# A decoder layer on one core: products that wait by chunk, normalised tokens written by ACT, bias row added by VectorE, context weights split two steps later

### What is the reference?

```python
D, H, DFF = (512, 16, 2048)
# memory: encoder layer over ctx (2, 77, 512), attention and feed-forward
y = tgt                                            # x, (2, 2048, 512)
yn = _ln(y, dec_n1_s, dec_n1_b)
y = y + _mha(yn, yn, dec_sa_in_w, dec_sa_in_b, dec_sa_out_w, dec_sa_out_b, sb)   # causal, relative bias
y = y + _mha(_ln(y, dec_n2_s, dec_n2_b), memory, dec_ca_in_w, dec_ca_in_b, dec_ca_out_w, dec_ca_out_b, cb)
h = _ln(y, dec_n3_s, dec_n3_b)
y = y + (jax.nn.relu(h @ dec_ff1_w.T + dec_ff1_b) @ dec_ff2_w.T + dec_ff2_b)
```

### What does the change do?

Four things. (1) In the projection stage, ACT takes the root of the first group's variance before it waits for the parameter columns, and the very first product waits for the low half chunk by chunk instead of for all four; the last three single steps of the first row maxima move up by one product. (2) In the output stage the normalised tokens are written by ACT (`centre`: scale by rstd, bias of minus mean times rstd, which VectorE computes into `shift`), the first query product of each group waits by chunk, and the scaling and the low halves are made two chunks ahead of the third and two ahead of the fourth query product. (3) There the bias row is added by VectorE in the residual loop; GpSimd no longer does it. (4) In cross-attention GpSimd loads and splits each weight piece two steps later.

```diff
@@ product @@
-def product(pe, out, terms):
+def product(pe, out, terms, arrived=lambda c: None):
     n = 3 * len(terms)
     k = 0
-    for (sh, sl), (mh, ml) in terms:
+    for c, ((sh, sl), (mh, ml)) in enumerate(terms):
+        arrived(c)
         for s, m in ((sh, mh), (sh, ml), (sl, mh)):
             last = pe.matmul(out, s, m, start=(k == 0), stop=(k == n - 1))
             k += 1
@@ Norm.normalise (VectorE) @@
         dve.reciprocal(self.rstd[:], self.std[:]).then_inc(s["rstd"], 1)
+        if self.shift is not None:
+            dve.wait_ge(s["rstd"], 2 * g.n + 1)
+            waits(dve, s["normed"], TT * g)
+            dve.scalar_tensor_tensor(self.shift[:], self.mv[:, :, 0], -1.0, self.rstd[:], ALU.mult, ALU.mult).then_inc(s["rstd"], 1)
+            return
@@ Norm @@
+    def centre(self, act, g, x):
+        s = self.s
+        act.wait_ge(s["rstd"], 2 * g.n + 2)
+        waits(act, s["turned"], KC * g)
+        for i in range(TT):
+            act.activation(self.xn[:, i, :], x[:, i, :], ACT.Identity, bias=self.shift[:, i:i + 1],
+                           scale=self.rstd[:, i:i + 1]).then_inc(s["normed"], 1)
+    def chunk_ready(self, pe, g, c):
+        pe.wait_ge(self.s["low"], KC * g + c + 2)
@@ project @@
-FIRST_AT = {88: (0, 1), 89: (2, 3), 90: (4, 5), 91: (6, 7), 92: (8, 9), 93: (10,), 94: (11,), 95: (12,)}
+FIRST_AT = {88: (0, 1), 89: (2, 3), 90: (4, 5), 91: (6, 7), 92: (8, 9), 93: (10, 11), 94: (12,)}
...
-                norm.wait_ready(pe, g)
+                if i:
+                    norm.wait_ready(pe, g)
...
-                    product(pe, ring[p % NR][:], terms).then_inc(s["mm"], 1)
+                    if p == 0:
+                        product(pe, ring[0][:], terms, lambda c: norm.chunk_ready(pe, group(0), c)).then_inc(s["mm"], 1)
+                    else:
+                        product(pe, ring[p % NR][:], terms).then_inc(s["mm"], 1)
...
+            norm.root(act, group(0))
             act.wait_ge(s["cols"], 48)
-            norm.root(act, group(0))
             norm.scale(act, group(0), 0, (s["mm"], 0))
@@ cross_attention (GpSimd) @@
-                n = q + LEAD + 1
-                if n <= jobs:
+                n = q + LEAD - 1
+                if 0 < n <= jobs:
                     if n < jobs:
                         split.load(pool, n)
                     split.split(pool, n - 1)
@@ attention_out, GpSimd @@
-            def slot(g, left):
-                pool.wait_ge(s[f"y{g.par}"], 16 * g.uses + 16)
-                for i in range(TT):
-                    pool.tensor_tensor(y[:, g.par, i, :], y[:, g.par, i, :], brow, ALU.add).then_inc(s["biased"], 1)
-            run(pool, NG, slot)
@@ attention_out, TensorE @@
-                    norm.wait_ready(pe, g)
...
-                        product(pe, qps[m % 2][:], [((wq[0][:, c, cols], wq[1][:, c, cols]), norm.pair(g.par, c))
-                                                    for c in range(KC)]).then_inc(sq["mm"], 1)
+                        terms = [((wq[0][:, c, cols], wq[1][:, c, cols]), norm.pair(g.par, c)) for c in range(KC)]
+                        if m == 0:
+                            product(pe, qps[0][:], terms, lambda c: norm.chunk_ready(pe, g, c)).then_inc(sq["mm"], 1)
+                        else:
+                            product(pe, qps[m % 2][:], terms).then_inc(sq["mm"], 1)
@@ attention_out, ACT @@
                 norm.root(act, Step(0, 0))
+                norm.centre(act, Step(0, 0), y[:, 0])
...
                     norm.root(act, g + 1)
+                    norm.centre(act, g + 1, y[:, 1 - g.par])
...
-                        if left and m == KC // 2:
-                            norm.scale(act, g + 1, 1 - g.par, (sq["mm"], KC * g))
+                        if left and m >= KC // 2:
+                            norm.scale(act, g + 1, 1 - g.par, (sq["mm"], KC * g), range(2 * m - KC, 2 * m - KC + 2))
@@ attention_out, VectorE: residual @@
+                dve.wait_ge(s[f"y{g.par}"], 16 * g.uses + 16)
                 for i in range(TT):
                     if further:
                         multiply(g + 1, i)
+                    dve.tensor_tensor(y[:, g.par, i, :], y[:, g.par, i, :], brow, ALU.add).then_inc(s["biased"], 1)
                     dve.wait_ge(s["mm"], TT * g + i + 1)
                     dve.wait_ge(s["biased"], TT * g + i + 1)
                     dve.tensor_tensor(y[:, g.par, i, :], ops[i][:], y[:, g.par, i, :], ALU.add).then_inc(s["y"], 1)
...
+            dve.wait_ge(s["cols"], ncol)
             residual(Step(0, 0), False)
-            dve.wait_ge(s["cols"], ncol)
...
-                        if left and m == KC // 2:
-                            norm.low(dve, g + 1, 1 - g.par)
+                        if left and m >= KC // 2:
+                            norm.low(dve, g + 1, 1 - g.par, range(2 * m - KC, 2 * m - KC + 2))
```

More of the change, by code:

```diff
@@ L195, with __init__ @@
 class Norm:
-    def __init__(self, k, name, sb_cols, ident, room=None, split=(), stats=None):
+    def __init__(self, k, name, sb_cols, ident, room=None, split=(), stats=None, shift=None):
         self.ident, self.cols = ident, sb_cols
@@ L210, in __init__ @@
         self.tp = [k.ps(f"{name}_tp{i}", [P, GW]) for i in range(2)]
+        self.shift = shift
         self.s = k.sems(name, "stat counted aggr eps std rstd normed turned scaled hi low")
@@ L1753, in attention_out @@
             qps = [k.ps(f"{name}_qps{i}", [P, GW]) for i in range(2)]
-            norm = Norm(k, f"{name}_ln", lncols, ident, norm_room(early[5]))
+            norm = Norm(k, f"{name}_ln", lncols, ident, norm_room(early[5]), shift=k.sb(f"{name}_ln_shift", [P, TT]))
             sq = k.sems(f"{name}q", "mm hi ev held q0 q1 q2 q3 ahead")
```

### What did one profiled run look like?

The page is one execution under the profiler, slowest core; times in us unless marked ns, Lnnn a source line. Parts: engine busy times, 40 slices in busy tenths (PEclk is TensorE's granted clock), DMA queues, the critical chain, the costliest instruction groups (busy, mean ns, idle before and its releaser), DMA issues. The chain is left out here.

```text
span 2808.8 us, 40054 instructions
## 1 busy us (share of the span) xinstructions
PE 2705.2 (96%) x12704; PEld 1794.2 (64%) x12704; DVE 1602.1 (57%) x3851; ACT 1238.1 (44%) x2624; POOL 417.4 (15%) x497
## 2 busy tenths in 40 slices
PE   7999989999999999999999889889999999999998
PEld 6788854444444444444444378767778888888886
DVE  5554367777777777777777288567643222122211
ACT  2322114555555555555555433488843323332231
POOL 5000021000000000000000422088557000000000
PEclk9999988999999999999999999999999999999999
DMA  7656653222222222222222388455431000000000
GB/s 222 220 187 207 196 155 80 69 68 67 69 69 69 69 70 69 69 68 62 58 60 49 101 219 255 179 178 181 154 115 40 31 30 31 30 0 30 31 16 16
DMA packets 138949, 272.96 MB, mean 97 GB/s; under 512 B 24885, under 2 KB 56117, under 8 KB 133498
## 3 DMA queue, kind: packets, MB, share of 16 engines
q1 hardware_dynamic: 133530, 255.14, 31.5%
q0 software_dynamic: 5216, 15.33, 1.9%
HBM read 176.02 MB, written 99.98 MB: 98 GB/s over the span
## 5 line engine op out<-in xcount | busy, mean ns | idle before, releaser
L1277 ACT ACTIVATE sa_pr<-sa_st 128x512 f32<-128x512 f32 (+3 forms) x1280 | 611.0, 532 | 538.2 <-DVE sa_st L1340 294.7
L1243 PE MATMUL sa_ov<-sa_pr,sa_v 128*33 128x512 f32 (+3 forms) x2560 | 535.8, 540 | 0.0
L1324 DVE TENSOR_REDUCE sa_part<-sa_mp 128x1 f32<-128x512 f32 x760 | 408.3, 584 | 115.0 <-PE sa_mp L1222 114.4
L1232 PE MATMUL sa_st<-sa_q,sa_k 97*128 97x512 f32 (+3 forms) x1280 | 441.7, 413 | 18.2 <-ACT sa_pr L1277 13.7
L1232 PEld LDWEIGHTS sa_st<-sa_q,sa_k 97*128 97x128 f32 x1280 | 217.0, 190 | 319.7 <-ACT sa_pr L1277 214.3
L1222 PE MATMUL sa_mp<-sa_k,sa_q 96*128 96x512 f32 (+1 forms) x1256 | 362.3, 382 | 10.6 <-PEq L1204 5.5
L1321 DVE CUSTOM_DVE_ANT_0 sa_mp<-sa_mp,sa_ub 128x512 f32<-128x512 f32 (+1 forms) x496 | 308.4, 665 | 76.9 <-PE sa_mp L1222 75.0
L148 PE MATMUL ff_f<-sa_q,ff_w 128*128 128x512 f32 x1024 | 336.5, 390 | 2.9 <-PEq L2039 2.9
L2034 PE MATMUL ff_o<-ff_w,ca_q 128*128 128x512 f32 x1280 | 330.2, 392 | 3.6 <-DVE ca_q L2085 3.6
L2085 DVE TENSOR_TENSOR ca_q<-ca_v,ca_q 128x512 fp32r<-128x512 f32 x128 | 95.8, 749 | 379.5 <-ACT ca_q L2069 379.5
L1243 PEld LDWEIGHTS sa_ov<-sa_pr,sa_v 128*33 128x33 f32 x2560 | 122.2, 111 | 256.6 <-issue 208.2
(11 more groups left out here) (239 smaller groups left out, 3283.7 us busy)
## 6 DMA issues: line engine op xcount, KB each, us to landing
sa_q<-scratch_q SPq DMA_DIRECT2D x96, 256.0 KB, 7.6
sa_k<-scratch_k SPq DMA_DIRECT2D x96, 256.0 KB, 8.6
scratch_q<-sao_qst SPq DMA_DIRECT2D x32, 512.0 KB, 4.2
ca_q<-scratch_q SPq DMA_DIRECT2D x32, 512.0 KB, 4.3
scratch_q<-sa_q SPq DMA_DIRECT2D x28, 512.0 KB, 7.8
scratch_k<-sa_q SPq DMA_DIRECT2D x28, 512.0 KB, 5.5
sa_v<-scratch_v SPq DMA_DIRECT2D x16, 528.0 KB, 13.5
scratch_o<-sa_osb SPq DMA_DIRECT2D x128, 66.0 KB
```

The source lines that it names most:

```text
L1232: pe.matmul(st[bank(u, h)][:, 0:w], ks[n.par][:, h, kb * P:(kb + 1) * P], qs[n.par][:, h, g * GW + c0:(g + 1) * GW], start=True, stop=True ...
L1243: last = pe.matmul(ov[64 * h:64 * h + VW, c0:GW], vs[n.par][:, kb, h, :], pr[:, u % 4, h, 0:GW - c0], start=(u in opens), stop=(u in ends))
L1277: act.activation(pr[:, u % 4, h, 0:w], st[bank(u, h)][:, 0:w], ACT.Exp, scale=SCALE).then_inc(s["exp"], 1)
L1324: dve.tensor_reduce(to, tile, AX_X, ALU.max).then_inc(s["red"], 1)
```

### How long did it take before?

| | before |
|---|---|
| time, median of 3 | 2810.82 us (2808.09 to 2813.54) |
| profiled execution | 2810.91 us, span 2808.8 us |
| TensorE busy | 2705.2 us, 96% |
| VectorE busy | 1602.1 us, 57% |
| ACT busy | 1238.1 us, 44% |
| GpSimd busy | 417.4 us, 15% |
| DMA | 272.96 MB, mean 97 GB/s |
| granted TensorE clock, mean | 0.987 of full |

### Faster or slower?

The kernel needs nearly the same time, 0.33% less.

The changed kernel takes 2799.7 us, the median of 20 runs (2796.12 to 2806.57); the kernel before takes 2809.64 us over 20 runs (2804.12 to 2813.87). The ratio is 0.9967, with a 95% interval of 0.9961 to 0.9974: 0.33% faster, about 9 us.

What follows compares the result with a forecast made beforehand. The prediction took TensorE, busy 96% of the span, to bound the kernel. Gains of 4 (opening), 4 (output stage) and 2.5 us (cross-attention), about 10 us, gave 2801 us, range 2790 to 2811.

Steps and rivals of the forecast that it cites:

- The opening: Projection stage's first product: root moved up, about 2 us, and wait by chunk, about 3 us; 4 of the 5 counted.
- The output stage: Output stage: normalisation leaves VectorE for ACT, four adds come instead, the opening loses, split scaling frees waits; net about 4 us gained.
- The term that was mis-sized: Output stage's groups: those that suffered gain 1 to 3.5 us, the others lose 0.5.
- GpSimd's adds beside VectorE: Output stage: VectorE's normalisation of four tiles takes 1.92 us with GpSimd quiet, 3.35 and 5.96 beside its bias adds.
- The bias row on VectorE: Output stage's opening: loses about 2.4 us, as ACT's scaling of group 0 sits behind the longer residual loop.
- The prediction's strongest case for the other side: Output stage: adds pace every group, 2.4 us over eight groups, opening gain lost: 2821 us; slower by over 0.2%, chance 0.10.
- The two waits of 1.15 us: Output stage: splitting ACT's scaling frees both waits, counted within the stage's net gain of about 4 us.
- Cross-attention: Cross-attention's first transposes: their 2.73 us wait for GpSimd goes when it splits the weight chunk two chunks later; 2.5 us gained.

### Why the prediction held as a sum, and which of its steps missed

The forecast was 2801 us, the sum of about 4 us gained in the opening, 4 in the output stage and 2.5 in cross-attention. The measured time is 2799.7, but the sum is right only because two of its terms are wrong in opposite directions, and that they cancel is luck.

**The opening, forecast 4 us gained: missed, nothing gained.** The prediction took the wait of 3.6 us for the first product's last low half as the limit of the opening. The early root and the wait by chunk did end the first two products about 5.5 us sooner, but TensorE then waited 5.1 us for ACT's square for the encoder, where it had not waited before. Each engine works in order: ACT takes the root of group 1 ahead of that square, and the root needs the tokens of group 1, whose load VectorE awaits until 27.0 us. In the longer idle time, from 28.5 us on, the granted clock fell to 0.50 (1.2 GHz) for 6.8 us. The Trainium skill, page "TensorE: Matmul & The Clock Gate", section "What's actually happening", says that the throttled clock is the default and activity releases it; the trace agrees, since the clock fell while TensorE stood idle and was back at 1.00 at 35.3 us, after TensorE had worked from 31.66 on. Up to 28.5 us the record reads 1.00 throughout, in the kernel before as well, where the first 24 multiplications of the projection took 8.07 us and the next 24 took 5.74; what slowed those first ones is open. The first transposes of group 1 come at 40.07, 38.49, 37.04 and 39.93 us in four kernels with the new opening and at 38.45, 37.95 and 39.23 in three with the old one. With the root and the normalisation of group 1 moved behind the second product they came at 35.14 us, so this order was what held the gain; but by 70 us most of that lead was gone too, through VectorE and another slow stretch. The first score product of self-attention starts at 400.1 to 403.6 us in the five kernels with an early root and at 400.9 to 401.9 in the three without. With the old opening and the old order of the weight pieces put back together, the ratio was 0.9967 (0.9955 to 0.9980), as with them.

**The output stage, forecast 4 us net from VectorE losing the normalised tokens: right mechanism, gained 10.9 between the two traces.** The main cause of the measured gain is that VectorE no longer writes the normalised tokens in its own order ahead of the residual loop. With that one move made alone in the kernel before, the output stage fell from 216.2 to 204.3 us and the kernel by a ratio of 0.9970 (0.9959 to 0.9981), against 0.9967 for the whole change. With everything else changed and only this move taken back, the stage rose from 205.3 to 212.7 us and the ratio to 0.9990 (0.9980 to 1.0000). What TensorE meets is VectorE's chain from one group's last low half to the next group's first evictions. In the changed kernel it ends 0.8 us ahead of need (evicted at 1709.32, third query product at 1710.08), and the move back lengthens it by some 1.8 us: TensorE then waited 0.8 us in each middle group, and a group took 24.7 us instead of 23.6.

The term that was mis-sized is a wait's price. The prediction counted 1 to 3.5 us for a group that suffered and 0.5 lost in the others; of the four middle groups, the two long ones gained 3.7 and 4.5 us and the others lost nothing. Of the 3.7, only 1.83 were the wait itself; the rest was PE's busy time, 25.43 us against 23.6 for the same multiplications, in the stretch at 1.2 GHz behind it. Waits of 0.8 us left no such stretch. Group 0 gained only 0.6 us as a whole, because its opening lost 3.2, and the last two groups gained 1.9.

**GpSimd's adds beside VectorE, counted as what made the groups suffer: right for the kernel before, nearly harmless once the tokens had moved.** Before, four normalised tiles took 1.92 us with GpSimd quiet and 5.96 beside its adds. The Trainium skill, page "SBUF — State Buffer", section "Who interferes with whom", says that the two share one pair of ports under an exclusive lock, so that the second to issue blocks; the trace agrees, since the tiles lengthen to about 1.5 us each beside adds of 1.4. The group whose tiles took 1.92 us had no wait at 23.62 us, one with 3.36 had none either, and the two with 5.96 and 4.33 (where a second run of adds also met the multiplications) were the long ones. So that chain had room while GpSimd was quiet: an estimate from the first long group, 4.04 us of lengthening less the 1.83 us waited, gives about 2.2 us. The move to ACT takes the tiles out of the chain and out of the adds' way at once: with that move alone, GpSimd still adding, no middle group took more than 24.4 us, and with the whole change but the bias row on GpSimd all four took 23.6. Silencing GpSimd instead, by giving its adds to VectorE with the tokens there too, gained only 3.5 of the stage's 10.9 us, since the adds lengthen the same chain by 3.2 us a group (the prediction counted 2.4). The tokens on VectorE with the adds on neither engine were not tried, so how much of the gain ending the meeting alone would give is not shown.

**The bias row on VectorE: a loss, forecast 2.4 us in the stage's opening, measured 3.2, by another path.** The prediction had ACT's scaling of group 0 come late behind a residual loop that is four adds longer. The transposes' wait for ACT fell instead, from 3.6 to 2.0 us. It was the second product that waited longer for the residual loop, 3.6 us against 1.6, and all waiting of the opening together grew by only 0.3 us. The other 2.9 us are the same multiplications at a lower clock. In all five kernels with the row on VectorE the second product waited 3.3 to 3.7 us and the clock fell to 0.50 there; in the three with it on GpSimd it waited 1.6 to 1.9 us and the clock did not fall there. With the row back on GpSimd the opening was 2.6 us shorter, the stage took 201.8 us, and the kernel 2795.85 us, ratio 0.9947 (0.9934 to 0.9959), below the whole interval of the changed kernel (0.9961 to 0.9974): without its third part the change would have been worth more.

The prediction's strongest case for the other side was that the adds set the pace of every group. That did not happen, since the chain kept 0.8 us of room. Its sum does not come out either: 2.4 us over eight groups and the 4 us of the opening on top of 2801 are 2824 us, not 2821.

**The two waits of 1.15 us in the stage's last two groups, forecast freed by splitting the scaling: right.** With the scaling in one piece again they returned, 1.09 us each, and the stage took 1.7 us more.

**Cross-attention, forecast 2.5 us from GpSimd's split of a weight piece moved out of the transposes' way: right in the traces.** Its time fell by 2.2 us between the two profiles. Over all traces it is 261.5, 263.8 and 262.2 us with the old order of the weight pieces and 259.1 to 260.0 with the new, and the wait for GpSimd is 3.7 to 5.6 us with the old and 0.6 to 1.6 with the new. Timed by itself this was not, and 2.5 us lie within the interval of the run in which it and the opening were put back together.

### What carries over to other kernels?

A busy share says little of an engine that TensorE waits for: with the normalised tokens back on VectorE it was busy 20.5 of 24.7 us and late in every middle group. Follow the chain in its program order from what starts it to what TensorE needs, and move the link that an idle engine can take. Ahead of pulling one wait forward, look for the next thing in line on each engine, above all a load that it stands at; and price a wait of TensorE with the slow stretch that may stand behind it, from windows of the same work with and without one. Take a change of several parts apart, too: here one part alone gave all of the gain, and another cost some of it.

### What did the runs show of the hardware?

A VectorE operation that meets a GpSimd add of 1.4 us takes about as long as the add: four normalised tiles went from 1.92 to 5.96 us, about 1.5 us each, and a multiplication from 0.68 to between 1.6 and 1.8 us, a later one to 1.2. It doesn't need the operation to be of one kind: normalisation, multiplication and the subtraction of high halves (1.37 to 3.44 us for two) all lengthened. Those that read TensorE's results from PSUM and stood between them stayed at 0.68 us.

ACT writes a normalised tile of 128 x 512, with scale and bias by column pointers, in 0.80 us, four in 2.94 us; VectorE, alone, takes 0.54 us and 1.92 us. The slower engine was the right one.

Before the change, the granted clock fell behind TensorE's waits of 3.59, 1.83 and 2.64 us in the output stage (ending at 1656.5, 1707.4 and 1759.2 us), and in no kernel behind the waits of up to 1.6 us in its query products. A wait's length alone does not decide it: the 2.34 us ahead of the stage's first product before, 1.86 us ahead of its second product with the bias row back on GpSimd, and 3.72 us in the projection stage's opening with the tokens back on VectorE were followed by no fall.
